# FFN to experts of a two-layer gated block: tile 0 first, column halves, context keys projected once

### What does this kernel compute?

```python
x = x + tanh(g_xattn[0]) * L0_xattn(layernorm(x), ctx, ctx, WK, WV, WQ)      # causal softmax
x = x + tanh(g_ffn[0]) * L0_ffn(layernorm(x), w_gate, w_up, w_down)
x = x + tanh(g_xattn[1]) * L1_xattn(layernorm(x), ctx, Wq, Wkv)
x = x + tanh(g_ffn[1]) * L1_ffn(layernorm(x), norm_w, wq, keys, expert_down, expert_up)

def L0_ffn(x, w_gate, w_up, w_down):            # bitlinear: act_quant(x) @ weight_quant(w).T
    return bitlinear(silu(bitlinear(x, w_gate)) * bitlinear(x, w_up), w_down)   # 128 -> 512 -> 128
def L1_xattn(h, ctx, Wq, Wkv):
    query = h @ Wq
    key, value = split(ctx @ Wkv, 2)
    return softmax(query @ key.T / sqrt(128)) @ value
def L1_ffn(x, norm_w, wq, keys, expert_down, expert_up):
    x_norm = x * rsqrt(mean(x * x) + 1e-5) * norm_w
    q = (x_norm @ wq).reshape(B, T, 8, 2, 128)
    sim = einsum('bthpd,hkpd->pbthk', q, keys)  # 8 heads, 2 halves of 32 keys: 1024 experts
    # top 16 of each half, top 16 of the 16x16 sums; the experts chosen are gathered
    hidden = gelu(einsum('btd,bthkd->bthk', x_norm, expert_down[idx])) * relu(scores)
    return einsum('bthk,bthkd->btd', hidden, expert_up[idx])
```

### What does the change do?

1. The product of the folded weights and the turned context is made once for both tiles (`project_keys`, into a new tile `kvT`), between the turn of the keys and the turn of `wq`, in place of six `keep_warm` matmuls; the weights are folded in the other order. `scores_tile` then needs the turned residual only, and `project_tile` and its copies go.
2. SiLU, the gated product, rounding, turn and down product of tile 0 are done in two halves of 256 columns; tile 1 stays whole. The down products go to other columns of PSUM.
3. The Exp table is loaded right after SiLU, ahead of the copy of the ternary down weights.
4. The turns of `expert_down` (`turn_down`), their copies, and the building of `pick_lo` go to later places; the order on TensorE, ScalarE and VectorE is changed so that steps of tile 0 come ahead of those of tile 1.
5. The turn of the second attention's probabilities of tile 1 and its copy go behind the first `sim` product, and the residual of tile 1 behind `best_half(0)`.

```diff
...
         slots = {2: work[:], 3: ring[0][:], 4: work[:], 5: ring[1][:], 6: ring[0][:], 7: work[:],
                  13: ring[0][:], 14: ring[1][:], 15: work[:]}
         projected = [summed[:, 0, :], ring[0][:, 0:P]]
+        contraction = [ring[1][:, 0:P], ring[0][:, 2 * P:3 * P]]
         sums = [summed, work.rearrange("p (c t) -> p c t", t=P)]
...
         xhatT = sb("xhatT", [P, SEQ])
         xsT = sb("xsT", [P, 2, SEQ])
         kqT = sb("kqT", [P, SEQ])
+        kvT = sb("kvT", [P, SEQ])
         v = sb("v", [P, 2, T, P])
         nmax = sb("nmax", [P, T])
         nmax_scaled = sb("nmax_scaled", [P, T])
...
             def fold(layer):
                 pe.wait_ge(w_inT_ready, layer + 1)
-                mm(ring[1][:, layer * P:(layer + 1) * P], w_inT[:, 2 * layer, :], w_inT[:, 2 * layer + 1, :],
+                a, b = ((0, 1), (3, 2))[layer]
+                mm(ring[1][:, layer * P:(layer + 1) * P], w_inT[:, a, :], w_inT[:, b, :],
                    start=True, stop=True).then_inc(w_qk_mm, 1)
             def values(layer, w):
...
                 pe.wait_ge(xhatT_ready, 1)
                 mm(ring[0][:, 512:512 + SEQ], w_qk[:, 0, :], xhatT[:], start=True, stop=True).then_inc(kq_mm, 1)
-            def project_tile(t):
+            def project_keys():
                 pe.wait_ge(w_qk_ready, 2)
-                pe.wait_ge(xsT_ready, t + 1)
-                mm(ring[0][:, t * 512 + P:t * 512 + 2 * P], w_qk[:, 1, :], xsT[:, 0, t * P:(t + 1) * P],
-                   start=True, stop=True).then_inc(kq_mm, 1)
+                mm(ring[1][:, SEQ:2 * SEQ], w_qk[:, 1, :], ctxT[:], start=True, stop=True).then_inc(kq_mm, 1)
             def scores(q):
                 pe.wait_ge(kqT_ready, 1)
...
                 mm(scored[0][q][:, q * P:n], identb[:], causal[:], start=False, stop=True).then_inc(scores_mm, 1)
             def scores_tile(q):
-                pe.wait_ge(kqT_ready, q + 2)
-                mm(scored[1][q][:, 0:SEQ], kqT[:, q * P:(q + 1) * P], ctxT[:], start=True, stop=True).then_inc(scores_mm, 1)
+                pe.wait_ge(kqT_ready, 2)
+                pe.wait_ge(xsT_ready, q + 1)
+                mm(scored[1][q][:, 0:SEQ], xsT[:, 0, q * P:(q + 1) * P], kvT[:], start=True, stop=True).then_inc(scores_mm, 1)
             def turn_probs(layer, q):
...
                     mm(ring[t][:, i * INNER:(i + 1) * INNER], hqT[:, t * P:(t + 1) * P], ffn_ternT[:, i, :],
                        start=True, stop=True).then_inc(done, 1)
-            def turn_hidden(t):
-
-                pe.wait_ge(hh_rounded, t + 1)
-                for c in range(IC):
-                    last = turn(ring[0][:, t * 512 + c * P:t * 512 + (c + 1) * P], hh[:, t, c * P:(c + 1) * P],
-                                ident[:])
+            def turn_hidden(t, part):
+
+                chunks = range(part * IC // 2, (part + 1) * IC // 2) if t == 0 else range(IC)
+                pe.wait_ge(hh_rounded, part + 1 if t == 0 else 3)
+                at = 0 if t == 0 and part == 0 else 512
+                for i, c in enumerate(chunks):
+                    last = turn(ring[0][:, at + i * P:at + (i + 1) * P], hh[:, t, c * P:(c + 1) * P], ident[:])
                 last.then_inc(hh_turned, 1)
-            def contract(t):
-                pe.wait_ge(silu_ready, T)
-                pe.wait_ge(hhT_ready, t + 1)
-                for c in range(IC):
-                    last = mm(ring[1][:, t * 512:t * 512 + P], hhT[:, t, c, :],
+            def contract(t, part):
+                chunks = range(part * IC // 2, (part + 1) * IC // 2) if t == 0 else range(IC)
+                pe.wait_ge(silu_ready, 3)
+                pe.wait_ge(hhT_ready, part + 1 if t == 0 else 3)
+                for c in chunks:
+                    last = mm(contraction[t], hhT[:, t, c, :],
                               ffn_ternT[:, 2, c * P:(c + 1) * P], start=(c == 0), stop=(c == IC - 1))
-                last.then_inc(down_mm, 1)
+                if chunks[-1] == IC - 1:
+                    last.then_inc(down_mm, 1)
             def turn_down(j):
...
                 last = turn(bank[1][:, i * P:(i + 1) * P], keys_in[:, i // 2, i % 2, :], ident[:])
             last.then_inc(keys_turned, 1)
             pe.wait_ge(v_ready, 2)
-            keep_warm(6, spare_value)
+            project_keys()
             turn_wq(0, flat(summed[:]))
-            pe.wait_ge(w_qk_ready, 2)
+            pe.wait_ge(kqT_ready, 2)
             turn_wq(1, ring[1][:])
             pe.wait_ge(abs_summed, 3)
             pe.wait_ge(ternT_ready, 2)
...
             fold_keys(1)
             turn_ternary(bank[1], 2)
             fold_keys(2)
+            fold_keys(3)
+            fold_keys(4)
+            turn_hidden(0, 0)
+            turn_hidden(0, 1)
+            fold_keys(5)
+            pe.wait_ge(ternT_ready, 3)
+            contract(0, 0)
+            contract(0, 1)
+            fold_keys(6)
+            fold_keys(7)
+            turn_xs(0, 0)
             turn_down(0)
-            turn_down(1)
-            turn_hidden(0)
-            for j in range(3, 6):
-                fold_keys(j)
-            pe.wait_ge(ternT_ready, 3)
-            contract(0)
-            keep_warm(6, spare_fold)
-            turn_hidden(1)
-            turn_xs(0, 0)
-            fold_keys(6)
-            project_tile(0)
-            contract(1)
-            fold_keys(7)
             scores_tile(0)
-            turn_xs(0, 1)
+            turn_hidden(1, 0)
             pe.wait_ge(w_folded_ready, 1)
             mm(ring[1][:, 512:512 + SIMW], centre[:], w_folded[:], start=True, stop=True).then_inc(w_sim_mm, 1)
-            project_tile(1)
-            pe.wait_ge(downT_ready, 2)
+            contract(1, 0)
+            pe.wait_ge(downT_ready, 1)
             turn_probs(1, 0)
+            turn_xs(0, 1)
+            turn_down(1)
+            attend(1, 0)
             scores_tile(1)
-            attend(1, 0)
-            keep_warm(10, spare_fold)
+            keep_warm(3, spare_fold)
             turn_xs(1, 0)
-            turn_probs(1, 1)
             pe.wait_ge(w_sim_ready, 1)
-            keep_warm(5, spare_fold)
+            keep_warm(8, spare_fold)
             pe.wait_ge(xsT_ready, T + 1)
             def less(t, part, ready, done):
...
             for j in range(2):
                 mm(first_sim[:, j], xsT[:, 1, 0:P], w_sim[:, j * SIMW // 2:(j + 1) * SIMW // 2], start=True,
                    stop=True).then_inc(sim_mm, 1)
+            pe.wait_ge(downT_ready, 2)
+            turn_probs(1, 1)
             attend(1, 1)
             less(0, sim_hm[:, 0, :, 0, :], sim_hi_ready, rest_mm)
             keep_warm(8, spare_sum)
...
                 act.wait_ge(kq_mm, 1)
                 cp(kqT[:], ring[0][:, 512:512 + SEQ]).then_inc(kqT_ready, 1)
-            def project_tile(t):
-                act.wait_ge(kq_mm, t + 2)
-                cp(kqT[:, t * P:(t + 1) * P], ring[0][:, t * 512 + P:t * 512 + 2 * P]).then_inc(kqT_ready, 1)
+            def project_keys():
+                act.wait_ge(kq_mm, 2)
+                cp(kvT[:], ring[1][:, SEQ:2 * SEQ]).then_inc(kqT_ready, 1)
             def values(layer):
                 act.wait_ge(v_mm, layer + 1)
...
                 act.wait_ge(wq_turned, j + 1)
                 cp(flat(wqT[:, EC * j:EC * (j + 1), :]), ps).then_inc(wqT_ready, 1)
-            def silu_of(t):
+            def silu_of(t, cols):
                 act.wait_ge(gate_mm, t + 1)
-                nc.scalar.activation(silu[:, t, :], ring[t][:, 0:INNER], ACT.Silu,
+                nc.scalar.activation(silu[:, t, cols], ring[t][:, cols], ACT.Silu,
                                      scale=adeq[:, 0, t:t + 1]).then_inc(silu_ready, 1)
+
+            def turned_hidden(part):
+                act.wait_ge(hh_turned, part + 1)
+                cols = slice(part * INNER // 2, (part + 1) * INNER // 2)
+                nc.scalar.activation(flat(hhT[:, 0])[:, cols], ring[0][:, part * 512:part * 512 + INNER // 2], ACT.Identity,
+                                     bias=minus_round[:, 0:1]).then_inc(hhT_ready, 1)
             act.wait_ge(w_turned, 1)
             cp(flat(w_inT[:, 0:2, :]), bank[0][:, 0:2 * P]).then_inc(w_inT_ready, 1)
...
             load_table(ACT.Silu)
             act.wait_ge(keys_turned, 1)
             cp(keysT[:].rearrange("p a q d -> p (a q d)"), bank[1]).then_inc(keysT_ready, 1)
+            project_keys()
             turned_wq(0, flat(summed[:]))
             turned_wq(1, ring[1][:])
...
                 cp(downT[:, j * 512:(j + 1) * 512], flat(summed[:, 4 * j:4 * j + 4, :])).then_inc(downT_ready, 1)
             act.wait_ge(adeq_ready, 2)
-            for t in range(T):
-                silu_of(t)
+            for part in range(2):
+                silu_of(0, slice(part * INNER // 2, (part + 1) * INNER // 2))
+            silu_of(1, slice(0, INNER))
+            load_table(ACT.Exp)
             ternary(2, bank[1])
-            load_table(ACT.Exp)
-            act.wait_ge(hh_turned, 1)
```

(91 more changed lines are left out.)

### What did one profiled run look like?

One profiled execution on the slowest core, in us unless ns is written; L12 is line 12 of the kernel. 1 busy time (PEld: TensorE's weight loads), 2 busy tenths in 40 slices (PEclk: granted clock), 3 DMA queues, 4 the chain that ended last, 5 costly groups with the idle time before them and its releaser, 6 DMA issues.

```text
span 76.5 us, 1957 instructions; the slowest of 8 cores (75.8 to 76.5 us)
## 1 busy us (share of the span) xinstructions
PE 67.0 (88%) x531; PEld 54.9 (72%) x531; DVE 59.5 (78%) x278; ACT 42.5 (56%) x80; POOL 34.6 (45%) x50
## 2 busy tenths in 40 slices
PE   1998999989896988998699899979999878999970
PEld 1987778878695976477558667627947767999960
DVE  1373366888887887664789979999999889999930
ACT  0704356699579835536699997959989170000000
POOL 4525600015000003201878999599999999200000
DMA  0756799996000000000000000000000000000001
GB/s 0 207 133 158 227 239 185 354 312 183 4 4 0 0 0 9 0 0 4 0 0 0 4 9 4 0 0 0 0 0 0 0 9 0 0 4 0 18 16 34
DMA packets 5408, 4.05 MB, mean 53 GB/s; under 512 B 277, under 2 KB 5014, under 8 KB 5398
## 3 DMA queue, kind: packets, MB, share of 16 engines
q1 hardware_dynamic: 5110, 3.80, 18.0%
q10 hardware_dynamic: 288, 0.13, 0.6%
HBM read 3.80 MB, written 0.13 MB: 51 GB/s over the span
## 4 chain that ended last, share of the span: by engine, by line
PE 37%; issue 16%; DVE 14%; POOL 12%; ACT 10%; DMA 6%; DVEq 1%; ACTq 1%; POOLq 0%
PE work L709 8%; DMA w_in<-in_L_xattn_WQ 6%; POOL weight L378 6%; POOL weight L398 4%; PE summed L723 3%; PE ring L723 3%; DVE top L1314 2%; DVE hh L1229 2%; ACT sim_hm L802 2%; ACT sim L802 2%; DVE gw L1387 2%; PE summed L431 2%; ACT splitT L802 1%; PE ring L649 1%; POOL cand L362 1%
## 5 line engine op out<-in xcount | busy, mean ns | idle before, releaser
L378 POOL TENSOR_TENSOR weight<-sim 128x1024 f32<-128x1024 f32 (+1 forms) x8 | 13.4, 1697 | 0.0
L329 POOL TENSOR_TENSOR rstd<-var_eps,mhalf 128x1 f32<-128x1 f32 x4 | 2.3, 572 | 16.5 <-DVE var_eps L1086 12.8
L709 PE MATMUL summed<-ident,weight 128*128 128x128 f32 x64 | 7.8, 273 | 0.5 <-POOL weight L398 0.5
L431 PE MATMUL summed<-warm_in 128*128 128x128 bf16 x63 | 6.8, 278 | 1.6 <-DVE warm_in L1042 1.6
L709 PEld LDWEIGHTS summed<-ident,weight 128*128 128x128 f32 x64 | 7.1, 141 | 1.3 <-issue 0.9
L709 PE MATMUL work<-ident,weight 128*128 128x128 f32 x64 | 7.3, 273 | 0.1
L431 PEld LDWEIGHTS summed<-warm_in 128*128 128x128 bf16 x63 | 6.0, 130 | 1.9 <-issue 1.6
L709 PEld LDWEIGHTS work<-ident,weight 128*128 128x128 f32 x64 | 7.0, 141 | 0.3 <-issue 0.3
L398 POOL TENSOR_TENSOR weight<-weight,mask 128x1024 uint32<-128x1024 uint32 x3 | 7.1, 2364 | 0.0
L1378 DVE SCALAR_TENSOR_TENSOR weight<-ring,theta,weight 128x1024 f32<-128x1024 f32 x5 | 6.3, 1279 | 0.2 <-ACT weight L802 0.2
L806 ACT ACT_TABLE_LOAD x4 | 5.1, 1283 | 2.2 <-DVE warm_in L1042 2.1
(11 more groups left out here) (227 smaller groups left out, 168.9 us busy)
## 6 DMA issues: line engine op xcount, KB each, us to landing
wq_in<-in_L_ffn_wq SPq DMA_DIRECT2D x2, 512.0 KB, 8.9
down_in<-in_L_ffn_expert_down SPq DMA_DIRECT2D x1, 512.0 KB, 10.9
up<-in_L_ffn_expert_up SPq DMA_DIRECT2D x1, 512.0 KB, 11.4
ffn_in<-in_L_ffn_w_gate SPq DMA_DIRECT2D x1, 256.0 KB, 5.2
ffn_in<-in_L_ffn_w_up SPq DMA_DIRECT2D x1, 256.0 KB, 6.8
ffn_in<-in_L_ffn_w_down SPq DMA_DIRECT2D x1, 256.0 KB, 5.3
keys_in<-in_L_ffn_keys SPq DMA_DIRECT2D x1, 256.0 KB, 6.4
xin<-in_x SPq DMA_DIRECT2D x1, 128.0 KB, 2.8
```

What stands on the lines that cost most here:

```text
L329: tt(rstd[:, t:t + 1], var_eps[:, t:t + 1], mhalf[:, t:t + 1], ALU.pow).then_inc(rstd_ready, 1)
L378: return tt(weight[:, u, a * NK:b * NK].rearrange("p (i j) -> p i j", j=NK), half[:, 0, a:b].unsqueeze(2).broadcast_to([P, b - a, NK]), ha ...
L431: mm(to, warm_in[:], warm_in[:], start=True, stop=True, skip_group_check=True)
L709: last = mm(sums[t][:, c, :], weight[:, u, c * P:(c + 1) * P], ident[:], start=(at == 0 and c % 4 == 0), stop=(at == HEADS - 1 and c % 4 = ...
```

### What were the times without the change?

| what | before |
|---|---|
| device time, median of 3 runs | 77.9 us (77.72 to 77.98) |
| time of the profiled execution | 78.01 us |
| its span, slowest core (all cores) | 76.5 us (75.8 to 76.5) |
| granted TensorE clock, all cores | 1.00 |
| TensorE (PE) matmul busy | 67.0 us, 88% |
| VectorE (DVE) busy | 59.5 us, 78% |
| ScalarE (ACT) busy | 42.5 us, 56% |
| GpSimd (POOL) busy | 34.6 us, 45% |
| shares of the chain that ended last | PE 37%, issue 16%, DVE 14%, POOL 12%, ACT 10%, DMA 6% |

### What was predicted before the run?

No single engine but a chain of short steps between TensorE, VectorE and ScalarE was taken to bound the kernel. Terms -0.1 and +1.1 us gave +1.0, taken as +0.8: 78.7 us, range 77.5 to 79.4.

### What happened to the run time?

Slower: a run takes 4.8% more time than it did.

| what | before | changed |
|---|---|---|
| device time, median | 77.87 us (77.72 to 77.98) | 81.49 us (81.26 to 81.76) |
| ratio to before, 95% interval | | 1.0477 [1.0445, 1.0509] |
| span by core | 75.8 to 76.5 us | 76.7 to 80.2 us |
| granted TensorE clock by core | 1.00 on all | 1.00 on one core, 0.957 to 0.978 on seven |

What follows compares the result with a forecast made beforehand.

Steps and rivals of the forecast that it cites:

- the sum: Whole kernel: 0.1 us gained at sim and 1.1 us lost behind it give +1.0 us, taken as +0.8.
- the FFN would start late: Ahead of the FFN: second wq turn waits for the context keys' copy, 1.2 us later; gate, up, SiLU about 1.1 later.
- the middle of the chain: FFN to sim: tile 0's residual about 1.4 us sooner, sim 1.2, if the FFN starts on time; late, 0.1 is left.
- the late residual of tile 1: Behind sim: residual moves from 37.50 to about 38.8 us; Gelu table load, low part, split, pair sums slip about 1.1 us.
- the copy of the turned probabilities hides: Behind sim: this copy, now ahead of the high part of sim, hides in the slip of about 1.1 us.

Runs made afterwards that it cites:

- the last three experiments: Changed kernel, wq wait filled, down turns back, other idle times filled: 79.44 us; that with tile 1's residual back: 78.48 us; kernel before with the regrouping alone: 81.38 us.
- the first three experiments: Changed kernel with the wait ahead of the second wq turn filled: 81.72 us; with the down turns back instead: 81.43 us; with both: 81.40 us.

### Why the prediction missed

The forecast was slower, which held, by 0.8 us, which did not: 81.49 us came, not 78.7.

**The step that failed: the clock had no term in the sum.** The sum was made of waits and steps at full clock; what the change does to the clock was put at nothing, without a reason, and it is the main cause of the time. The change took eight 128-column turns of the expert down weights and six warm matmuls (small ones whose result is not used) out of TensorE's list between the gate product and the turn of tile 0's residual, and let key products of 32 columns do the filling. From about 26 to 29 us on the granted clock then stood at 0.50, the lower of its two levels (1.2 of 2.4 GHz), for 3 to 7 us on seven of eight cores, and the matmuls of that stretch took up to nearly twice as long: 1057 ns against 594 on the core that kept its clock, for the product that makes `w_sim`. The fallen cores ended 1.3 to 2.75 us later than that core. The kernel before with this regrouping alone took 81.38 us instead of 77.83; the changed kernel with the down turns put back and its idle times filled with warm matmuls kept its clock and took 79.44 us, 2.05 us less than the changed kernel. The device time is that of the slowest core, so it is enough that any core falls: with the down turns put back three of eight cores were at full clock, with the wait ahead of the second wq turn filled too six of eight, and both kernels still took 81.4 us.

The Trainium skill, page "TensorE: Matmul & The Clock Gate", section "What's actually happening", says that the gate has two levels and that the default is the low one, which activity lifts. The levels agree with this trace, 1.00 and 0.50. The same page, under "A second HAM failure mode: psum-queue depth-cycling" (HAM is its name for what sets the gate), tells of a kernel where TensorE "micro-idles between MM groups frequently enough" that the clock swings between the levels. The traces here are like it in that no long idle time stands ahead of the fall: on all seven fallen cores the longest wait between the gate product and the fall was 0.65 to 0.66 us, for the rounded hidden row. They do not show that such waits are the cause: it is a single one, and the kernel before has it too, with 0.58 us, and kept 1.00.

**That the FFN would start late: right; the middle of the chain was mis-sized twice.** The second wq turn was forecast 1.2 us late behind the copy of the context keys; it came 1.30 us late. The gate product was forecast 1.1 us late and was 0.8. The new order of the FFN was to bring the residual of tile 0 1.4 us forward against that; on the one core at full clock this residual came 0.26 us later than before, so the order brought 0.5 us. From there to the first sim product the forecast lost 0.2 us of the gain, and the trace gained 0.9 us. The sim product was forecast 0.1 us sooner and was 0.63 us sooner: two errors that partly cancel.

**That the late residual of tile 1 would hold back the low part of sim: right.** The residual was forecast 1.3 us late and was 1.45 late, the low part 1.1 us late and was 1.15. With this residual alone put back, at full clock, the time fell from 79.44 to 78.48 us.

**The sum at full clock held, in part by luck.** It was +1.0 us, rounded down to +0.8; the core that never fell ended 1.17 us later than before. Added to the 77.87 us of before that is 79.0 us, inside the range of 77.5 to 79.4. But it was added up as 0.1 us gained at the sim product and 1.1 us lost behind it, and by that split the trace has 0.63 us gained and 1.8 us lost up to the low part of sim: the late residual stands on VectorE behind the maxima of sim, and those began 0.33 us later than before in spite of the early sim product, right behind the 0.53 us in which `pick_lo` is built, which the change moved there. That the two errors of the split nearly cancel is luck.

**That the copy of the turned probabilities hides: right only behind the late residual.** With the residual back in its place, the attention product of tile 1 waited 0.62 us for that copy, the residual still came 0.74 us later than before, and the low part 0.43 us later. The last 0.65 us over the kernel before are not explained by this: the first selection then waited for no other engine but followed VectorE's own thresholds, which were 0.77 us late, again from the maxima behind `pick_lo`. That is read from the trace; no run took it apart.

**What stays open.** Which of the places counts how much for the clock, and whether it is the width of the matmuls or the time that TensorE is in use. In the 4.5 us that begin 6.5 us after the start of the turn of the keys on the same core, TensorE was busy for 3.92 us before and for 3.76 us in the changed kernel, so the matmuls there were not only narrower but filled less time:

```profile
22.28:26.78 4.50, 3.92 (x39) 3.72 (x39) 3.77 (x13) 3.70 (x7) 0.00 (x0) 1.00 0.01 2
```

```profile
22.12:26.62 4.50, 3.76 (x34) 3.53 (x33) 3.40 (x10) 4.04 (x8) 0.00 (x0) 1.00 0.00 2
```

The two rows are of the slowest core of each. In the kernel before with the regrouping alone it was 3.30 to 3.31 us on the five cores with the full clock all through it, four of which fell later; with all idle times filled it was 4.42 us. Filling the wait ahead of the wq turn did nothing by itself (81.72 us, all eight cores fell); putting the down turns back held 3 of 8 cores (17 of 32 over four executions), both together 6 of 8 (19 of 32), and only these with the last idle times filled held all (39 of 40 over five). Which core falls differs from execution to execution.

### What carries over to other kernels?

Warm matmuls and turns that look like mere filling in a latency-bound stretch (one bound by a chain of short steps) can also hold the clock, so an edit that takes them out, moves them, or puts narrower products in their place has to be priced with the clock as well as with the chain: here the chain cost 1.2 us and the clock more than 2. Look at the granted clock core by core first; one core that stayed at full clock gives the cost of the order by itself, and the difference to the others that of the clock. And when an instruction is moved within an in-order engine, follow what it releases two steps on: a 0.35 us residual, put behind one more group of maxima on VectorE, held up a table load on ScalarE and with it the end by 0.7 us on a core at full clock (0.96 us in the device time).

### What did the runs show of the hardware that was not expected?

- The clock fell without any long idle time of TensorE: in the changed kernel the seven fallen cores waited for at most 0.66 us at a time between the gate product and the fall. In the 4.5 us that begin 6.5 us after the start of the turn of the keys TensorE was busy for 3.76 us on core 1, which fell to 0.50, and just as long on core 0, which kept 1.00; before it was 3.92 us. A difference of that size does not stand out in a profile, and between the cores of one execution there was none: the list of instructions had changed, the busy share hardly had.
- The fall comes in lengths: in the changed kernel about 3.5 us (mean clock of the execution 0.978, the last output operation 1.3 us later than on core 0) and about 7 us (0.957, 2.5 to 2.75 us later). Core 4 reached 0.957 by two of the shorter ones, at 12 and at 29 us, and ended 1.9 us later. In the kernel before with the regrouping alone one core had 0.50 for about 10 us (0.936).
- Cores of one execution of the same program differ: in the changed kernel seven or eight of eight fell, with the down turns back and the wq wait filled two to five, not the same ones each time.
- The kernel before is near such a fall itself. Of its seven executions timed beside the last three experiments, three had one core with a mean clock of 0.976 to 0.978 and took 79.64 to 80.03 us, where the other four took 77.74 to 77.83 us; on the chip of the first three experiments no core had a mean clock below 0.997.
